# Two pads that shift the SBUF addresses of the matmul operands in a fused attention and mixture-of-experts kernel

**Profiler page.** How to read it: one execution, slowest core, us unless ns; L and a number is a source line. 1 busy time by engine, 2 the same in 40 slices (tenths; PEclk the granted TensorE clock), 3 DMA queues, 4 the chain that set the end, 5 groups by cost and what they waited for, 6 DMA issues and landing times.

```text
span 175.8 us, 3601 instructions
## 1 busy us (share of the span) xinstructions
PE 166.9 (95%) x1317; PEld 155.8 (89%) x1317; DVE 133.0 (76%) x437; ACT 73.6 (42%) x137; POOL 84.4 (48%) x92
## 2 busy tenths in 40 slices
PE   7779778999999999999999999999999999999993
PEld 2357238999999999999999999999999999999993
DVE  0699997999998797999979797999777712433451
ACT  3489803774454443432261634322423234223330
POOL 2598929799988242532234405522352124133231
PEclk9965799999999999999999999999999999999999
DMA  4998751622000000111000000210000002010001
GB/s 137 304 389 317 186 186 26 216 30 59 4 0 7 2 0 0 14 20 60 4 0 2 4 0 0 30 44 20 0 6 0 0 4 27 7 58 4 0 0 60
DMA packets 4881, 9.77 MB, mean 56 GB/s; under 512 B 480, under 2 KB 3120, under 8 KB 4864
## 3 DMA queue, kind: packets, MB, share of 16 engines
q1 hardware_dynamic: 4816, 9.47, 18.6%
q0 software_dynamic: 48, 0.08, 0.1%
HBM read 7.98 MB, written 1.05 MB: 51 GB/s over the span
## 4 chain that ended last, share of the span: by engine, by line
PE 86%; DVE 10%; issue 1%; POOL 1%; DVEq 0%; ACT 0%; POOLq 0%
PE gate L368 27%; PE up L368 25%; PE down L399 8%; PE down L401 8%; PE down L407 8%; DVE work L635 4%; DVE top L631 4%; PE gate L432 2%; PE misc L321 1%; PE misc L337 1%; PE misc L335 1%; PE misc L313 1%; PE sim_ps L401 1%; PE sim_ps L407 1%; PE sim_ps L399 1%
## 5 line engine op out<-in xcount | busy, mean ns | idle before, releaser
L856 POOL TENSOR_TENSOR h_lo<-h,h_hi 128x512 fp32r<-128x512 f32 (+1 forms) x36 | 42.0, 1168 | 74.7 <-ACT h_hi L553 71.6
L553 ACT ACTIVATE h_hi<-h 128x512 fp32r<-128x512 f32 (+1 forms) x32 | 19.4, 605 | 40.4 <-DVE h L739 34.1
L368 PE MATMUL gate<-yT_hi,w_hi 128*128 128x256 f32 x136 | 35.8, 287 | 0.5 <-ACT yT_hi L516 0.5
L368 PE MATMUL gate<-yT_hi,w_lo 128*128 128x256 f32 x136 | 34.6, 278 | 0.0
L368 PE MATMUL up<-yT_hi,w_hi 128*128 128x256 f32 x128 | 32.3, 277 | 0.0
L368 PE MATMUL up<-yT_hi,w_lo 128*128 128x256 f32 x128 | 32.3, 276 | 0.0
L399 PE MATMUL down<-w_hi,h_hi 128*128 128x256 f32 x125 | 31.8, 283 | 0.0
L401 PE MATMUL down<-w_lo,h_hi 128*128 128x256 f32 x125 | 31.5, 281 | 0.0
L850 POOL TENSOR_TENSOR w_lo<-raw,w_hi 128x1024 fp32r<-128x1024 f32 (+1 forms) x13 | 29.8, 2298 | 1.6 <-DVE y L669 0.8
L631 DVE MAX8 top<-work 128x8 f32<-128x256 f32 x72 | 26.9, 415 | 0.2
L735 DVE TENSOR_TENSOR h<-gate,c_sb 128x512 f32<-128x512 f32 (+1 forms) x24 | 15.4, 642 | 15.0 <-ACT gate L535 14.9
(11 more groups left out here) (134 smaller groups left out, 265.3 us busy)
## 6 DMA issues: line engine op xcount, KB each, us to landing
raw<-wpack SPq DMA_DIRECT2D x12, 512.0 KB, 4.6
xs<-x SPq DMA_DIRECT2D x4, 256.0 KB, 8.1
out<-xs SPq DMA_DIRECT2D x8, 128.0 KB, 1.8
c_sb<-cT SPq DMA_DIRECT2D x4, 128.0 KB
raw<-wpack SPq DMA_DIRECT2D x1, 256.0 KB, 3.8
qk_sb<-qk_in SPq DMA_DIRECT2D x1, 192.0 KB, 7.0
qk_sb<-qk_in SPq DMA_DIRECT2D x1, 96.0 KB, 2.5
const_sb<-const POOLq DMA_DIRECT2D x1, 80.0 KB, 3.4
```

Source lines behind the costliest of these rows:

```text
L368: last = pe.matmul(dst[s % 2][:, q * NTOK:(q + 1) * NTOK], w[:, wk], y_part[:, g, k * NTOK:(k + 1) * NTOK], start=(y_part is yT_hi and k = ...
L553: act.activation(h_hi[:, s % 3, 0:cols], h32[:, s % 2, 0:cols], ACT.Copy).then_inc(hhi_done, 1)
L856: pool.tensor_tensor(h_lo[:, s % 3, 0:cols], h32[:, s % 2, 0:cols], h_hi[:, s % 3, 0:cols].bitcast(F32), ALU.subtract).then_inc(hlo_done, 1)
```

**Old kernel.**

- median of 3 runs: 177.3 us (177.08 to 177.65)
- profiled execution, its own time: 177.56 us
- its span in the profile: 175.8 us
- mean granted TensorE clock: 0.971
- busy: TensorE, weight load: 166.9 us (95%), 155.8 us (89%)
- busy: VectorE, ScalarE, GpSimd: 133.0 (76%), 73.6 (42%), 84.4 us (48%)
- gate and up matmuls, down matmuls: 792, 400

**Computes.**

```python
def xattn(h, adj_raw, Wq, Wk, gamma_raw):      # h = ctx_512, adj_raw = layernorm(x)
    sim = einsum('bhnd,bhmd->bnm', Q, K) / (sqrt(d) * H)
    threshold = top_k(sim, 76)[0][:, :, -1:]
    A = sigmoid(sim) * (sim >= threshold)
    A = (A + swapaxes(A, -1, -2)) * 0.5
    return (1 - sigmoid(gamma_raw)) * adj_raw + sigmoid(gamma_raw) * A

def ffn(y):                                    # y = layernorm(x)
    ...                                        # combine = top-2 softmax weights
    h = silu(einsum('bsh,ehi->besi', y, w_gate)) * einsum('bsh,ehi->besi', y, w_up)
    moe_out = einsum('besh,bse->bsh', einsum('besi,eih->besh', h, w_down), combine)
    shared_out = (silu(y @ sw_gate) * (y @ sw_up)) @ sw_down
    return moe_out + shared_out * sigmoid(y @ shared_gate_w)

x = x + tanh(g_xattn) * xattn(ctx_512, layernorm(x), Wq, Wk, gamma_raw)
x = x + tanh(g_ffn) * ffn(layernorm(x))
```

**Patch.** Two tiles that no instruction uses are put between the others: `y_pad` of 480 bytes per partition in front of `yT_hi`, and `h_pad` of 96 bytes in front of `silu_sb`. All tiles behind them move. No instruction is added, removed or reordered.

```diff
+H_PAD = 24
+Y_PAD = 120
...
         y = sb("y", [P, 2, D])
+        sb("y_pad", [P, Y_PAD])
         yT_hi = sb("yT_hi", [P, NB, 2 * NTOK], F32R)
         yT_lo = sb("yT_lo", [P, NB, 2 * NTOK], F32R)
...
         act_out = sb("act_out", [P, 1])
+        sb("h_pad", [P, H_PAD])
         silu_sb = sb("silu_sb", [P, 2, 512])
         h32 = sb("h32", [P, 2, 512])
         h_hi = sb("h_hi", [P, 3, 512], F32R)
```

**Outcome.** Slower: a run takes 1.2% more time than it did.

| | before | after |
|---|---|---|
| median | 177.31 us (177.08 to 177.65, 6 runs) | 179.45 us (178.81 to 181.22, 6 runs) |
| ratio, 95% interval | | 1.0124 (1.0087 to 1.0161) |
| profiled execution: own time, span | 177.56, 175.8 us | 179.01, 177.2 us |
| first gate matmul to last down matmul | 145.23 us | 147.75 us |

The kernel became 1.2% slower. The page after: the chain of waits, and busy time by stretch of the span, as in the earlier trace rows.

What follows compares the result with a forecast made beforehand. The prediction took TensorE's matmul pace to bound the kernel: gains of 3.6 us in gate and up and 3.6 us in down make 7.2 us, less 1.2 us leaves 6 us, so 171.3 us, range 167.5 to 176.0.

Steps and rivals of the forecast that it cites:

- TensorE sets the end, and only its pace can change the time: Whole kernel: TensorE's work is 86% of the chain of waits, never idle from 30 to 80 us; only matmul pace matters.
- The gap between down (118.3 ns) and gate and up (114) comes from their distances, 32 and 64 bytes: Down against gate and up matmuls: two SBUF reads collide less as operands lie further apart; gap 4.5 ns.
- The cost goes on falling by 4.5 ns for each 32 bytes, so that all run at 109 ns at 96 bytes: Gate, up and down matmuls: at distance 96 bytes all would run at about 109 ns.
- the theory of colliding reads: Matmul operands in SBUF: the moving and stationary reads collide, less as their distance modulo 512 grows; 4.5 ns per 32 bytes.
- Down gains 3.6 us, gate and up 3.6: 400 down matmuls gain 9 ns each, 792 gate and up matmuls 4.5 ns each: 7.2 us in all.
- 1.2 us are not gained where VectorE and GpSimd are nearly full: Deduction for a faster TensorE meeting busy VectorE (45 to 80 us) and GpSimd (30 to 45 us): 1.2 us.
- The strongest way to the other side: Rival: cost repeats with a shorter period; all 1,192 matmuls pay 118.3 ns, gate and up lose 3.8 us; slower, chance 0.10.
- the four microseconds that the prediction read: TensorE timeline from 102.10 us: twelve down matmuls at 118.3 ns, two groups of gate and up at 114 and 113.
- Down is slow for its two alternating tiles, and the time stays: Rival in the down matmuls: alternating tiles, not addresses, make them slow; flat outcome, chance 0.13 for no change.

**Why the prediction was wrong.**

The kernel became slower because the move of yT took the fast pace away from gate and up. With their moving operand 64 bytes below the stationary one, these 792 matmuls had run at 114.7 ns on average, most groups at 114 and some at 118; at 96 bytes every group runs at 117 to 119, 118.0 on average. That is 2.6 us, nearly all of it seen in the stretch from the first gate to the last down matmul (145.23 to 147.75 us), for 2.1 us in the median (177.31 to 179.45). With this move alone, and the h tiles where they had been, the kernel took 179.96 us, the whole loss, with gate and up at 118.1 ns.

- *TensorE sets the end, and only its pace can change the time.* Right. TensorE has no idle time from 30 to 80 us after the change either, at the full granted clock, and in all six experiments, too, the time followed the matmuls' pace.
- *The gap between down (118.3 ns) and gate and up (114) comes from their distances, 32 and 64 bytes.* This held in part. With down at 64 bytes as well, four of its groups came down to 113 or 114 ns, which it did at no other distance, but most stayed at 117.5; its mean was 117.1, and the kernel took 177.33 us against 177.45 before. The distance makes the fast pace possible and does not set it alone.
- *The cost goes on falling by 4.5 ns for each 32 bytes, so that all run at 109 ns at 96 bytes.* This is the step that failed, and it turned the direction round. Two points do not make a line: the paces are 119.1 to 120.0 ns at 0, about 118 at 32 (down), 114 or 118 at 64, about 118 at 96 and 118.7 at 128 (down). Nothing was faster than at 64 bytes. Of the theory of colliding reads only the near end was borne out: with all operands at the same address modulo 512 the kernel took 182.24 us.
- *Down gains 3.6 us, gate and up 3.6.* Down gained nothing (118.3 ns before, 118.2 after); gate and up lost 2.6 us.
- *1.2 us are not gained where VectorE and GpSimd are nearly full.* It never came to that: TensorE did not get faster.
- *The strongest way to the other side: the cost repeats with a shorter period, and gate and up pay 118.3 ns as down does, 181 us.* This is the pace that came. The time was sized too high because gate and up were taken to run at 113.5 ns everywhere before; their mean was 114.7. The trace of before has groups at 118.3 ns, behind transposes, outside the four microseconds that the prediction read. Its reason was not borne out: a cost that is alike at 32 and 96 bytes by a period of 64 would be low again at 0 and 128, and both are slow (119 to 120 and 118.7 ns).
- *Down is slow for its two alternating tiles, and the time stays.* Not borne out: with the same tiles at 64 bytes some of down's groups ran at 113 to 114 ns, and the time of the change did move.

What the move of the h tiles does by itself the prediction did not foresee: with it alone the kernel took 178.69 us, 0.67% more, although down kept its pace (118.2 ns) and the operands of gate and up had not moved. There most gate and up groups run at about 118 ns; the ones behind the down group that ends with high parts, and a few others, run at about 114. The two losses do not add up in the change, since the move of yT already takes the whole fast pace away.

Open is the mechanism below this. That the pace depends on addresses is shown, since the pads change nothing else. That it is the distance of the two operands rests on one kernel, the one with all distances at 64 bytes: gate and up kept their pace there with both operands 32 bytes further, and down reached the fast pace there alone. The pads also moved tiles that only the other engines use, and no run moved these alone. That the read of the next weights meets the read of the moving operand is only argued, because no run made the one without the other. What decides between the two paces at 64 bytes is open, too: it is not the order of the instructions, since with the h tiles moved alone the first gate and up group of a batch, behind the same sequence, ran at 118 ns in one batch and at 114 in another.

**What to carry to other kernels.**

Where TensorE is the limit and matmuls follow each other without a gap, read the pace from the starts of consecutive matmuls over the whole trace, by kind of group, before extrapolating from a few microseconds: the same matmul can have two paces. A pad moves every tile behind it; here pads cost up to 2.5% without changing an instruction, so a change that shifts tiles is compared at equal addresses. A rule for good distances is not to be had from two points: try a few, time them, and keep the arrangement that is measured best; here that was the one before, and the one with all distances at 64 bytes equals it (177.45 and 177.33 us).

**What the runs showed of the hardware.**

- The pace of back-to-back float32r matmuls of 256 columns with a 128x128 weight load each goes from 113.8 to 120 ns between kernels that differ in addresses alone, and in part within one kernel, at a granted clock of 1.00, the 2.4 GHz level. Of the distances tried (0, 32, 64, 96 and 128 bytes, the moving operand below the stationary one modulo 512) only 64 showed the fast pace, in gate and up and in down.
- The Trainium skill, "TensorE: Matmul & The Clock Gate", section "Step-by-step: what each phase is for", says that loading the next tile's weights takes no SBUF read bandwidth from the running matmul. By that rule the weight load would be no reason for the distance of the two operands to matter; here the distance does matter (177.45 us against 182.24 with all distances at 0), though no run shows that the weight load is what is met.
- The Trainium skill, "TensorE: Matmul & The Clock Gate", section "Wait — 56ns, not 53.3ns?", gives a warm start-to-start of N / 2.4 GHz + 2.5 ns, measured there for bf16. An estimate from it for 256 columns is 109.2 ns; the fastest groups of 24 here took 113.8, and no group of twelve came under 113.6.
- Two paces exist at equal addresses, and a group can change from one to the other in its middle (120 ns for four matmuls, 113 for the next three, in the kernel before). Which one comes is not fixed by the order of the instructions: with the h tiles moved alone, the same place of the program ran at 118 ns in one batch and at 114 in another.
